# Pre-scan steps two attention slots later, and the scan's states and copy of B three words further on

## The chip, the cores and the metric

The kernel runs on one core of one Trainium2 chip. The metric is the device time of one execution in microseconds (us): the median of the runs, with the lowest and highest beside it. A profile belongs to one execution of its own.

## What is computed

`x` is `[4, 128, 32, 32]` f32: four images of 128 channels by 1024 pixels. Four residual layers follow each other, each with a group normalisation in front:

```python
x = x + L0(gn(x))   # attention: 4 heads of 32, 1024 x 1024 softmax, output projection and bias
x = x + L1(gn(x))   # 3x3 convolution of signs with signs, and one of products of three signs
x = x + L2(gn(x))   # 3x3 convolution of signs with ternary weights, scaled by channel
x = x + L3(gn(x))   # selective scan, below
```

```python
xs = layernorm(tokens) * ln_g + ln_b
xin, z = split(xs @ W_in)                       # 256 channels each
xin = silu(depthwise_conv(xin, 4 taps) + conv_b)
dbl = xin @ W_x                                 # 8 columns for dt, 16 of B, 16 of C
dt = softplus(dbl[..., :8] @ W_dt + b_dt)
h = exp(dt * A) * h + dt * B * xin              # 256 channels x 16 states, over 1024 tokens
y = sum(h * C, states) + xin * D_skip
out = (y * silu(z)) @ W_out
```

The layers do not mix images.

## The kernel before, in words

Each engine has a program of its own, in the order in which it is written, and engines wait for each other through counting semaphores. So what an engine has ahead of an instruction in its own order can hold that instruction up, whatever that is.

**Woven phases.** `phases_ag(j, i)` works off the attention of image j and, for image i = j - 1, the layers L1, L2 and all of L3 that comes before the scan (called hops). The attention is cut into 32 units (eight blocks of 128 query rows by four heads) and runs over 37 slots: in slot s TensorE makes the scores of unit s (four bf16 matmuls, L822 and L823), then the eight transposes of unit s - 2 (L841); VectorE takes the row maximum of unit s (L1133); ScalarE copies transposes out (L589) and takes the exponential of unit s with its row sums (L600). Score s waits for the exponential of unit s - 2. Every fourth slot, at 6, 10, ..., TensorE adds a P·V group for a block (64 matmuls, L852, and a transpose of the reciprocals, L865); in slots 12, 20, 28 and 36 the output projection (L870). VectorE takes reciprocals of the row sums in every fourth slot (L1143, waits for the exponential of the slot before) with their copy (L1147), and in slots 7, 11, ... two operations that scale the block (L1151, L1155).

**The table of hops.** `hops` (L230) lists each hop with the number of slots by which it moves on against the one ahead of it. In every slot each engine does its part of the attention first and then its parts of the slot's hops. The hops in order: the sign convolution `("l1", m)` in two halves (12 matmuls, L904), the ternary one `("l2", m)`, the statistics of a group norm (`mean`, `var`), layernorm (`centred`, `ln_var`, `ln_out`), the in-projection `("in", c, m)` (TensorE L922, copied out by VectorE L1230), the four taps of the depthwise convolution (VectorE L1237, L1240), `silu` (ScalarE L641), `dbl` (L930), `dt`, softplus (`soft_exp`, `soft_one`, `soft_err`, `soft_log`), the products for the scan (`step`: dt, and u = dt * xc on GpSimd for the first half of the channels, on VectorE for the second), and `bc_high` to `bc_parts`, which split B and C into bf16 parts (VectorE L1258). From `bc_parts` TensorE spreads C over the partitions at slot 33 (L950), behind the last exponential.

**Scan.** `phase_b(i, following)` works off 32 units (half of the channels, quad of states, tile). ScalarE makes the decay (L675), VectorE the input for three of four tiles (L1298) and the scan in two halves (L1325); GpSimd makes the input of the fourth tile (L496) from `b_copy`, a copy of B that ScalarE makes, and multiplies each state by C (L503), except the last, which VectorE does (L1358); TensorE sums over the states (L981). `gate_outputs` (L1309) takes each half of the channels out. Three buffers take turns as states: the two halves of `conv`, which held the depthwise convolution before, and part of `pre`:

```python
states = [conv[:, 0, :], conv[:, 1, :], pre[:, 0, TAPS - 1:TAPS - 1 + L]]
```

`TAPS` is 4, `L` is 1024. Tiles are laid out one behind the other in each partition.

**SyncE.** It stores dt and u to DRAM (L433) and loads them back eight times per half, replicated over partitions (L444); those of the first half also wait for the last row maximum.

**Order of the program.** The attention of image 0 alone; then, for images 0, 1 and 2, a woven phase with the attention of the next image, and the scan; then image 3's hops, part of them already in the scan of image 2, and its scan.

Of the kernel before, what the change touches and what calls it, by code (L numbers as in the profile page):

```python
# [15 lines left out]
ALU = mybir.AluOpType  # L16
# [4 lines left out]
L = H * W  # L21
# [61 lines left out]
def build(nc, x, pack, raw, out):  # L83
# [3 lines left out]
    with ExitStack() as ctx:  # L87
        def sb(name, shape, dt=F32):
            return ctx.enter_context(nc.sbuf_tensor(name, shape, dt))
# [60 lines left out]
        pre = sb("pre", [128, DHALVES, TAPS - 1 + L])  # L150
        conv = sb("conv", [128, DHALVES, L])
        gate = sb("gate", [128, DHALVES, L])
# [27 lines left out]
        db_u = t_buf  # L180
        b_copy = sb("b_copy", [128, L])
        states = [conv[:, 0, :], conv[:, 1, :], pre[:, 0, TAPS - 1:TAPS - 1 + L]]
# [34 lines left out]
        for counted in (prep_act, prep_pe, prep_dve, prep_pool, *parts_stored, stacked):  # L217
# [12 lines left out]
        hops = [  # L230
            ("l1_mean", 0), ("l1_products", 0), (("l1", 0), 0), (("l1", 1), 1), ("l2_mean", 1), (("l2", 0), 2), (("l2", 1), 1),
            ("mean", 2), ("var", 1), ("xs", 1), (("centred", 0), 0), (("centred", 1), 1), (("ln_var", 0), 1),
# [101 lines left out]
        def flat(banks):  # L334
            return banks[:, :, :].rearrange("p b n -> p (b n)")
# [138 lines left out]
        def _(pool):  # L474
# [11 lines left out]
            def phase_b(j, following):  # L486
                for n, key in enumerate(scan_units[:-1]):
                    hf, q, t = key
                    if t == 1:

                        if q == 0:
                            pool.wait_ge(replicated[hf * 4 + 3].sem, replicated[hf * 4 + 3].at(j, "u"))
                        pool.wait_ge(b_copied.sem, b_copied.at(j, (hf, q)))
                        if n >= 1:
                            pool.wait_ge(state_ready.sem, state_ready.at(j, (scan_units[n - 1], 1)))  # L495
                        pool.tensor_tensor(db_u[:, (n + 2) % 3, :], replica[:, hf, 1, 3, :], b_copy[:, :], ALU.mult).then_inc(pool_input_ready.sem, 1)  # L496
                    pool.wait_ge(state_ready.sem, state_ready.at(j, (key, 1)))
# [28 lines left out]
        def _(act):  # L526
# [136 lines left out]
            def phase_b(j, following):  # L663
                for n, key in enumerate(scan_units):
# [12 lines left out]
                    if t == 2:  # L677
                        act.wait_ge(input_ready.sem, input_ready.at(j, key))
                        if n > 2:
                            act.wait_ge(pool_input_ready.sem, pool_input_ready.at(j, scan_units[n - 3]))  # L680
                        act.activation(b_copy[:, :], flat(b_rep), ACT.Copy).then_inc(b_copied.sem, 1)  # L681
                    if following is not None:
# [791 lines left out]
```

## Time and profile before

| | us |
|---|---|
| median of 3 runs | 1060.16 |
| lowest, highest | 1057.81, 1060.64 |
| profiled execution, its own time | 1058.24 |
| its span | 1056.4 |
| TensorE busy in the span | 809.5 (77%) |
| VectorE busy | 818.8 (78%) |
| ScalarE busy | 617.7 (58%) |
| GpSimd busy | 378.6 (36%) |

The granted TensorE clock was 0.89 of full speed over the span. The span is what the profile covers, 1.8 us less than the execution's own time. Shares over the whole span mix two kinds of stretches, the woven phases and the scans, which have different limits; the rows below are therefore read stretch by stretch. The second woven phase lies from 389.50 to 512.60 us and its scan from 512.60 to 627.50.

### The profile page before, as it was taken

How to read it: one execution, taken by the hardware profiler on the slowest of the kernel's cores; microseconds unless marked ns; L12 is line 12 of the kernel's file. 1: busy time of each engine (PE TensorE's matmuls, PEld its weight loads, DVE VectorE, ACT ScalarE, POOL GpSimd, SP SyncE). 2: the span in 40 equal slices, each digit the busy share in tenths (PEclk: the TensorE clock that was granted, in tenths of full speed). 3: DMA queues.
4: the chain of work that ended last, by engine and by line, in shares of the span. 5: the costliest groups of instructions: out<-in, count | busy, mean ns of one | idle time of the engine just before them, and what ended most of it. 6: DMA issues, size and time to landing. Idle time of an engine off the chain costs nothing. (4 is left out here: it accounts for less than half of the span.)

```text
span 1056.4 us, 14202 instructions
## 1 busy us (share of the span) xinstructions
PE 809.5 (77%) x4796; PEld 370.8 (35%) x4796; DVE 818.8 (78%) x886; ACT 617.7 (58%) x979; POOL 378.6 (36%) x180
## 2 busy tenths in 40 slices
PE   4899989998577778999667779899677667536676
PEld 2465646555112125655311215565412112111111
DVE  0455455868999966679899986596899997789997
ACT  4677747687654527778664535868645442354442
POOL 0010000001688820001378860000177673038785
PEclk9599999999878899999888899999978888758888
DMA  4006100003700700001720340000640000073000
GB/s 199 20 31 157 35 20 2 2 2 139 280 16 30 171 26 1 2 1 42 274 104 30 88 102 20 2 2 1 239 160 1 0 0 20 0 266 132 1 0 20
DMA packets 24891, 69.66 MB, mean 66 GB/s; under 512 B 2416, under 2 KB 7024, under 8 KB 24560
## 3 DMA queue, kind: packets, MB, share of 16 engines
q1 hardware_dynamic: 24816, 68.71, 19.6%
q8 instruction: 41, 0.67, 0.3%
q14 instruction: 34, 0.28, 0.1%
HBM read 53.50 MB, written 15.20 MB: 65 GB/s over the span
## 5 line engine op out<-in xcount | busy, mean ns | idle before, releaser
L675 ACT ACTIVATE bank<-shared,minus_a 128x512 f32<-128x512 f32 x256 | 176.4, 691 | 195.6 <-DVE conv L1325 126.3
L981 PE MATMUL bank<-probs,par 128*32 128x512 f32 x512 | 227.6, 675 | 32.6 <-POOL probs L503 32.3
L503 POOL TENSOR_TENSOR probs<-conv,c_rep 128x1024 f32<-128x1024 f32 x84 | 197.7, 2358 | 104.7 <-DVE conv L1325 95.0
L1133 DVE TENSOR_REDUCE neg_max<-bank 128x1 f32<-128x1024 f32 x128 | 155.8, 1220 | 75.5 <-PE bank L819 47.4
L589 ACT ACTIVATE shared<-bank 128x512 f32<-128x512 f32 x256 | 139.7, 598 | 71.5 <-PE bank L841 71.0
L600 ACT ACTIVATE probs<-bank,neg_max 128x1024 f32<-128x1024 f32 x128 | 143.8, 1123 | 43.6 <-DVE neg_max L1133 41.6
L514 POOL TENSOR_TENSOR u<-dt,xc 128x1024 f32<-128x1024 f32 x4 | 10.8, 2699 | 433.7 <-DVE dt L1282 433.7
L841 PE MATMUL bank<-par,probs 128*128 128x128 f32 x1024 | 141.8, 283 | 9.0 <-ACT shared L589 8.7
L841 PEld LDWEIGHTS bank<-par,probs 128*128 128x128 f32 x1024 | 120.7, 145 | 59.9 <-issue 22.6
L1298 DVE TENSOR_TENSOR t_buf<-shared,bank 128x1024 f32<-128x1024 f32 x96 | 114.8, 1196 | 2.6 <-DMA shared<-scan_dram 2.3
L1325 DVE TENSOR_TENSOR_SCAN conv<-bank,conv,t_buf 128x512 f32<-128x512 f32 x88 | 112.5, 1279 | 4.9
L981 PEld LDWEIGHTS bank<-probs,par 128*32 128x32 f32 x512 | 46.3, 118 | 196.9 <-issue 110.2
L1325 DVE TENSOR_TENSOR_SCAN conv<-bank,t_buf 128x512 f32<-128x512 f32 x88 | 106.4, 1209 | 3.1 <-issue 0.2
L496 POOL TENSOR_TENSOR t_buf<-shared,b_copy 128x1024 f32<-128x1024 f32 x32 | 76.8, 2399 | 40.7 <-ACT b_copy L681 14.8
L957 PE MATMUL bank<-bc_parts,select 96*128 96x512 bf16 x64 | 23.8, 460 | 86.1 <-ACT b_copy L681 86.1
L503 POOL TENSOR_TENSOR probs<-pre,c_rep 128x1024 f32<-128x1024 f32 x40 | 80.3, 2008 | 7.1 <-DVE pre L1325 7.0
L822 PE MATMUL bank<-shared 128*128 128x512 bf16 x192 | 73.6, 383 | 3.1 <-ACT probs L600 2.0
L823 PE MATMUL bank<-shared 128*128 128x512 bf16 x192 | 73.5, 383 | 0.0
L852 PE MATMUL bank<-shared,v_t 128*32 128x128 f32 x2048 | 71.3, 279 | 0.0
L852 PEld LDWEIGHTS bank<-shared,v_t 128*32 128x32 f32 x2048 | 61.6, 112 | 7.2 <-issue 6.3
L1325 DVE TENSOR_TENSOR_SCAN pre<-bank,pre,t_buf 128x512 f32<-128x512 f32 x40 | 51.1, 1279 | 2.2
L1325 DVE TENSOR_TENSOR_SCAN pre<-bank,t_buf 128x512 f32<-128x512 f32 x40 | 48.2, 1206 | 1.5 <-issue 0.5
(176 smaller groups left out, 938.4 us busy)
## 6 DMA issues: line engine op xcount, KB each, us to landing
shared<-scan_dram SPq DMA_DIRECT2D x64, 512.0 KB, 7.5
shared<-parts_dram SPq DMA_DIRECT2D x48, 256.0 KB, 8.3
parts_dram<-bc_work SPq DMA_DIRECT2D x12, 384.0 KB, 2.6
scan_dram<-dt SPq DMA_DIRECT2D x8, 512.0 KB, 5.0
scan_dram<-u SPq DMA_DIRECT2D x8, 512.0 KB, 5.6
shared<-raw_dram SPq DMA_DIRECT2D x1, 3392.0 KB, 13.6
x_in<-x_dram SPq DMA_DIRECT2D x4, 512.0 KB, 6.4
out_dram<-u SPq DMA_DIRECT2D x4, 512.0 KB, 2.7
```

The lines of the kernel that those rows point to most:

```text
L496: pool.tensor_tensor(db_u[:, (n + 2) % 3, :], replica[:, hf, 1, 3, :], b_copy[:, :], ALU.mult).then_inc(pool_input_ready.sem, 1)
L503: pool.tensor_tensor(weighted[:, n % 3, :], states[n % 3], c_rep[:, q, :], ALU.mult).then_inc(weighted_ready.sem, 1)
L589: act.activation(probs_t[:, c % 2, h, 4 * g:4 * g + 4, :].rearrange("p c n -> p (c n)"), turn[:, g, :], ACT.Copy).then_inc(turn_taken.sem, 1)
L600: act.activation(probs[:, s % 3, :], flat(scores[s % 2]), ACT.Exp, bias=neg_max[:, s:s + 1], accum_out=row_sum[:, s:s + 1]).then_inc(probs ...
L675: act.activation(decay[(2 * n + m) % 3], replica[:, hf, 0, t, m * HALF:(m + 1) * HALF], ACT.Exp, scale=minus_a[:, tile * QUADS + q:tile * ...
L822: pe.matmul(scores[s % 2][:, m, :], q_main[:, h, rows], k_main[:, h, keys], start=True, stop=False)
L841: last = pe.transpose(turn[:, g, k * 128:(k + 1) * 128], probs[:, v % 3, (4 * g + k) * 128:(4 * g + k + 1) * 128], ident)
L852: last = pe.matmul(heads_out[h * DH:(h + 1) * DH, 0:128], v_t[:, k, h * DH:(h + 1) * DH], probs_t[:, c % 2, h, k, :], start=(k == 0), stop ...
L981: last = pe.matmul(y_acc[m][t * 32:(t + 1) * 32, :], sum_states, weighted[:, n % 3, m * HALF:(m + 1) * HALF], start=False, stop=(q == QUAD ...
L1133: dve.tensor_reduce(neg_max[:, s:s + 1], flat(scores[s % 2]), AX.X, ALU.max, negate=True).then_inc(max_ready.sem, 1)
L1298: dve.tensor_tensor(db_u[:, n % 3, :], replica[:, hf, 1, t, :], flat(b_rep), ALU.mult).then_inc(input_ready.sem, 1)
L1325: dve.tensor_tensor_scan(state[:, cols], decay[(2 * n + m) % 3], db_u[:, n % 3, cols], 0.0 if m == 0 else state[:, HALF - 1:HALF], ALU.mul ...
```

## The change

The hop `("l1", 0)` moves on by two slots instead of none, so that it and every hop after it in the table stand two slots later; `l1_mean` and `l1_products` stay. `conv` becomes a view that starts three words into a larger tile, and so does `b_copy`; GpSimd's product of `b_copy` with the replica names `b_copy` first. No instruction is added or left out. Line numbers of the changed kernel are two higher from that place on.

```diff
@@ -148,7 +148,9 @@
-        conv = sb("conv", [128, DHALVES, L])
+
+        conv_from_3 = sb("conv_from_3", [128, DHALVES, TAPS - 1 + L])
+        conv = conv_from_3[:, :, TAPS - 1:TAPS - 1 + L]
@@ -178,7 +180,7 @@
-        b_copy = sb("b_copy", [128, L])
+        b_copy = sb("b_copy", [128, TAPS - 1 + L])[:, TAPS - 1:TAPS - 1 + L]
@@ -228,7 +230,7 @@
-            ("l1_mean", 0), ("l1_products", 0), (("l1", 0), 0), (("l1", 1), 1), ("l2_mean", 1), (("l2", 0), 2), (("l2", 1), 1),
+            ("l1_mean", 0), ("l1_products", 0), (("l1", 0), 2), (("l1", 1), 1), ("l2_mean", 1), (("l2", 0), 2), (("l2", 1), 1),
@@ -493,7 +495,7 @@
-                        pool.tensor_tensor(db_u[:, (n + 2) % 3, :], replica[:, hf, 1, 3, :], b_copy[:, :], ALU.mult).then_inc(pool_input_ready.sem, 1)
+                        pool.tensor_tensor(db_u[:, (n + 2) % 3, :], b_copy, replica[:, hf, 1, 3, :], ALU.mult).then_inc(pool_input_ready.sem, 1)
@@ -678,7 +680,7 @@
-                        act.activation(b_copy[:, :], flat(b_rep), ACT.Copy).then_inc(b_copied.sem, 1)
+                        act.activation(b_copy, flat(b_rep), ACT.Copy).then_inc(b_copied.sem, 1)
```

On TensorE at the start of a woven phase (in the loop) the first sign convolution's half (L904: nine matmuls from `padded`, three from `triple`) stood ahead of score(2) (L822, L823) and the first transposes (L841). Before:

```order
L904 MATMUL bank<-padded,sign 128x512 [waits g_dve]
L904 MATMUL bank<-padded,sign 128x512 x8
L904 MATMUL bank<-triple,prod 128x512 x3
L898 REGISTER_ALU [waits g_act]
L904 MATMUL bank<-padded,sign 128x512 [waits g_dve]
...
L822 MATMUL bank<-shared 128x512 [waits probs_ready]
...
L841 MATMUL bank<-par,probs 128x128 [waits probs_ready,y_steps]
```

And now:

```order
L824 MATMUL bank<-shared 128x512 [waits probs_ready]
...
L843 MATMUL bank<-par,probs 128x128 [waits probs_ready,y_steps]
L843 MATMUL bank<-par,probs 128x128 x7
L895 ISA
L898 ISA [waits g_act]
L906 MATMUL bank<-padded,sign 128x512 [waits g_dve]
...
L824 MATMUL bank<-shared 128x512 [waits probs_ready]
```

Score(2) and the transposes of the first unit, with their waits for the first exponential and for the output of the scan before, now come ahead of the convolution, and another score stands between its halves.

On VectorE, between the layernorm's last operation (L1224) and the copies out of the in-projection (L1230, `pre` from TensorE's bank), before:

```order
L1224 TENSOR_SCALAR t_buf<-t_buf,par 128x1024 [waits g_dve]
...
L1133 TENSOR_REDUCE neg_max<-bank 128x1 [waits scores_ready]
L1132 REGISTER_ALU
L1133 TENSOR_REDUCE neg_max<-bank 128x1 [waits scores_ready]
L1228 REGISTER_ALU
L1230 COPY pre<-bank 128x512 [waits g_pe]
```

And now:

```order
L1226 TENSOR_SCALAR t_buf<-t_buf,par 128x1024 [waits g_dve]
...
L1135 TENSOR_REDUCE neg_max<-bank 128x1 [waits scores_ready]
...
L1153 COPY inv_cols<-bank 128x128 [waits heads_ready]
...
L1157 TENSOR_TENSOR attn<-bank,inv_cols 128x128 [waits heads_ready,heads_taken]
...
L1135 TENSOR_REDUCE neg_max<-bank 128x1 [waits scores_ready]
L1145 RECIPROCAL row_inv<-row_sum 128x4 [waits probs_ready]
...
L1149 COPY inv_rep<-row_inv 128x128 [waits heads_ready,inverse]
...
L1232 COPY pre<-bank 128x512 [waits g_pe]
```

The two operations that scale a block, the reciprocal with its wait for an exponential, and its copy now stand ahead of the first copy.

On TensorE at the hop after `silu`, the first `dbl` matmul (L930, from `xc`), before:

```order
L841 MATMUL bank<-par,probs 128x128 x3
L849 REGISTER_ALU [waits turn_taken]
L852 MATMUL bank<-shared,v_t 32x128 [waits heads_taken]
L852 MATMUL bank<-shared,v_t 32x128 x31
L864 REGISTER_ALU
L865 MATMUL bank<-par,inv_rep 128x128 [waits inverse]
...
L930 MATMUL bank<-xc,par 104x512 [waits g_act]
```

And now:

```order
L824 MATMUL bank<-shared 128x512 [waits probs_ready]
...
L843 MATMUL bank<-par,probs 128x128 [waits turn_taken]
L843 MATMUL bank<-par,probs 128x128 x3
L930 REGISTER_ALU
L931 REGISTER_ALU [waits g_dve]
L932 MATMUL bank<-xc,par 104x512 [waits g_act]
```

The P·V group (L852) and the transpose behind it (L865) no longer stand between the slot's transposes and `dbl`.

## Rows read from the trace of the kernel before

**Rows 1.** Busy table: stretch, us, PE, PEld, DVE, ACT, POOL (count), clock, DMA.

```profile
389.50:512.60 123.10, 111.42 (x1002) 68.77 (x1002) 85.07 (x114) 88.77 (x149) 2.65 (x1) 0.99 0.10 36
...
512.60:627.50 114.90, 76.86 (x177) 20.13 (x178) 110.38 (x98) 60.29 (x90) 92.37 (x43) 0.85 0.37 114
```

**Rows 2.** Groups by form: line, engine, operation, count, then busy us, mean ns.

```profile
L503 POOL TENSOR_TENSOR probs<-conv,c_rep 128x1024 f32<-128x1024 f32 x84 | 197.7, 2358 | 104.7 <-DVE conv L1325 95.0 <-PE bank L981 9.7
...
L503 POOL TENSOR_TENSOR probs<-pre,c_rep 128x1024 f32<-128x1024 f32 x40 | 80.3, 2008 | 7.1 <-DVE pre L1325 7.0
...
L496 POOL TENSOR_TENSOR t_buf<-shared,b_copy 128x1024 f32<-128x1024 f32 x32 | 76.8, 2399 | 40.7 <-ACT b_copy L681 14.8 <-DVE pre L1325 9.6 <-DVE conv L1325 8.0
...
L1325 DVE TENSOR_TENSOR_SCAN conv<-bank,conv,t_buf 128x512 f32<-128x512 f32 x88 | 112.5, 1279 | 4.9
...
L1325 DVE TENSOR_TENSOR_SCAN pre<-bank,pre,t_buf 128x512 f32<-128x512 f32 x40 | 51.1, 1279 | 2.2
```

**Rows 3.** Timeline (start us, duration us, instruction, idle before it), a scan's end.

```profile
371.16 2.35 POOL L496 TENSOR_TENSOR t_buf<-shared,b_copy 128x1024 f32<-128x1024 f32 x1 [0.93 <-DVE pre L1325]
...
375.42 2.35 POOL L503 TENSOR_TENSOR probs<-conv,c_rep 128x1024 f32<-128x1024 f32 x1
...
376.54 2.31 DVE L1358 TENSOR_TENSOR probs<-conv,c_rep 128x1024 f32<-128x1024 f32 x1 [0.22 <-DVE conv L1325]
```

**Rows 4.** Timeline of VectorE, `gate_outputs(0)` in the first and the last scan.

```profile
325.30 1.29 DVE L1309 TENSOR_TENSOR dt<-bank,gate 128x512 f32<-128x512 f32 x2 [0.78 <-PE bank L981]
...
995.98 1.29 DVE L1309 TENSOR_TENSOR dt<-bank,gate 128x512 f32<-128x512 f32 x2 [1.25 <-PE bank L981]
```

**Rows 5.** Timeline, front of the first, second and third woven phase.

```profile
141.27 2.16 PE L904 MATMUL bank<-padded,sign 128*128 128x512 bf16 x9 [0.60 <-DVE triple L1193]
...
142.38 1.11 ACT L600 ACTIVATE probs<-bank,neg_max 128x1024 f32<-128x1024 f32 x1 [2.65 <-DVE neg_max L1133]
...
394.86 2.16 PE L904 MATMUL bank<-padded,sign 128*128 128x512 bf16 x9 [0.90 <-DVE res L1200]
...
635.42 2.14 PE L904 MATMUL bank<-padded,sign 128*128 128x512 bf16 x9
...
636.33 1.28 DVE L1371 TENSOR_TENSOR u<-bank,res 128x512 f32<-128x512 f32 x2
```

**Rows 6.** Timeline of TensorE, second phase, the square's sum.

```profile
419.02 0.38 PE L889 MATMUL bank<-g_small,par 128*128 128x1 f32 x2 [1.08 <-ACT t_buf L617]
```

**Rows 7.** Timeline, second phase, layernorm to in-projection.

```profile
432.80 1.02 PE L915 MATMUL bank<-t_buf,par 128*128 128x512 f32 x2
...
437.64 1.95 PE L852 MATMUL bank<-shared,v_t 128*32 128x128 f32 x64
...
438.14 2.35 DVE L1133 TENSOR_REDUCE neg_max<-bank 128x1 f32<-128x1024 f32 x2
...
441.50 1.13 PE L922 MATMUL bank<-t_buf,par 128*128 128x512 f32 x2 [0.78 <-DVE pre L1230]
```

**Rows 8.** Timeline, second phase, silu and the first `dbl`.

```profile
467.63 2.19 ACT L641 ACTIVATE xc<-conv,par 128x1024 f32<-128x1024 f32 x2
...
468.84 1.72 PE L930 MATMUL bank<-xc,par 128*104 128x512 f32 x3 [0.41 <-ACT xc L641]
```

**Rows 9.** Timeline, end of the second phase.

```profile
500.62 1.27 DVE L1258 SCALAR_TENSOR_TENSOR bc_parts<-bc_work,par,t_buf 96x1024 bf16<-96x1024 bf16 x1
...
504.32 1.04 PE L950 MATMUL bank<-bc_parts,select 96*128 96x512 bf16 x4 [0.69 <-ACT probs L600]
...
512.62 1.21 DVE L1298 TENSOR_TENSOR t_buf<-shared,bank 128x1024 f32<-128x1024 f32 x1
```

**Rows 10.** Timeline, store of u; listing of line 444, the replica loads.

```profile
497.79 0.32 SPq L433 DMA_DIRECT2D scan_dram<-u  x1
...
L444 SPq DMA_DIRECT2D shared<-scan_dram x8: 565/604/1398, 503.1 to 508.5; - x8
...
DMA to landing us min/median/max: 3.6/7.8/9.8
```

## The prediction

> **What bounds the kernel now.** I read the busy table by stretch first [rows 1]. Its two stretches are one attention phase with the pre-scan steps of the image before woven in, and the scan that follows. In the phase TensorE is busy 111.42 of 123.10 us and VectorE 85.07, so TensorE sets the pace and is idle for only 11.7 us. In the scan VectorE is busy 110.38 of 114.90 us and GpSimd 92.37; VectorE sets the pace. The kernel has three woven phases (for images 0, 1 and 2 of the pre-scan steps) and four scans. The view of groups by form [rows 2] then gives GpSimd's price per operation, the timeline gives the waits around single hops [rows 3 to 9], and the listing of DMA issues the replicas [rows 10]. All waits below are read at one phase and taken for all three, except at the front, where the phases differ.
>
> The rows come from an execution of 1058.24 us; the median of the three runs is 1060.16. I sum against 1058.24 and add the 1.92 at the end. A change of 0.3%, about 3.2 us, is what can be told from none.
>
> **The move by three words.** No instruction is added. `conv` and `b_copy` start three words later, and in GpSimd's multiply of L496 the operands change places. GpSimd's product of a state with `c_rep` takes 2358 ns when the state is in `conv` (84 of them) and 2008 ns when it is in `pre` (40) [rows 2]: same line, operation and shape. The one thing I see that sets them apart is that `pre`'s state begins three words into its tile, and `conv`'s at a multiple of eight words, as `c_rep` does. After the change all the states are off that multiple, and so is `b_copy`; I take 0.35 us off 84 + 32 operations. The nearest rows bound each at 0 and 0.39 (2399 less 2008). VectorE's scans take 1279 ns in either place [rows 2], so nothing is put down for VectorE, or for ScalarE, whose rows show no such pair.
>
> Little of that is on the path, since GpSimd has 22 us to spare in a scan. Two places count. At the end of a scan VectorE's last product [rows 3] starts at 376.54 and takes 2.31 us, though a product of the same shape takes 1.21 at 512.62 [rows 9], with GpSimd idle; it ends about 1.1 us after the GpSimd product that began at 375.42 and ran for 2.35. So VectorE's own work appears to be held until GpSimd stops. Of the three GpSimd operations that end there two get shorter by 0.35: 0.7 us earlier, four times, is 2.8 us; the bounds are 0 and 4 x 1.10 = 4.4. In the middle of a scan `gate_outputs(0)` waits for TensorE's sum over the last GpSimd product of the first half [rows 4]: four waits, the first 0.78 and the last 1.25, 3.3 us together. GpSimd works without a pause there over more than three shortened operations, over 1.05 us, so the three smaller waits go, and nearly all of the last: 3.3. Together **-6.1 us**, bounds 0 and -7.7.
>
> The Trainium skill speaks against this, in "GPSIMD Engine Reference", section "3.1 Elementwise — side-by-side cycle accounting": it puts about 2.6 cycles for an element of `tensor_tensor` down to two input streams that take turns at one read port, a floor that has no address in it. The rows have two prices for one shape, so the floor is not the whole of it here; by the page alone this term would be 0 and the sum 6.1 higher (the third rival).
>
> **The hops two slots later.** `("l1", 0)` now advances the slot by two, so each hop from there on stands behind two more slots of attention on every engine. All instructions stay; I count only who waits.
>
> *Front.* TensorE's second sign convolution waits 0.90 us for `res`, at 394.86 [rows 5]; now a score and eight transposes stand between the two. That saves 0.9 in each phase. But the first convolution gives way to score(2) and the transposes, and what these wait for is late twice. In the first phase the convolution ran from 141.27; score(2) must wait for exp(0), which ends at 142.38 + 1.11 = 143.49, a loss of 2.2. In the third it ran from 635.42; the transposes wait for the outputs of the image before, 636.33 + 1.28 = 637.61, with a score in between, four matmuls at the pace of the nine at 141.27 (2.16 / 9 = 0.24 each, an estimate of 0.9 together), a loss of 1.3. Net 2.2 + 1.3 - 2.7 = **+0.8**.
>
> *Mean and variance.* TensorE waits 1.08 us for the square [rows 6]. The P·V group of slot 10 now stands close ahead of it; ScalarE however has the same queue of exp and transposes to take, so the square ends as much later. I take 0; the other bound is -1.1 in each phase.
>
> *Layernorm to in-projection.* From the last variance matmul (432.80) to the second in-projection (441.50) 8.7 us go by [rows 7], the P·V group at 437.64 with its 1.95 among them, and the second projection still waits 0.78 for VectorE's copy. The P·V group is thus cover: VectorE is in two row maxima until 438.14 + 2.35 = 440.5 and could not have copied earlier. After the change P·V stands ahead of 432.80, and VectorE has the reciprocal (which waits for an exp of the slot before) and its copy ahead of the first copy `pre`. So the 8.7 us stay and 1.95 of work falls out of them: **+2.0 in each phase**, bounds 0 (the wait for the reciprocal does not bind, and the copy comes as much earlier) and 2.0.
>
> *Silu.* ScalarE, its table loaded, makes `xc` from 467.63 to 469.8 [rows 8]. TensorE does a P·V group until then, and its first `dbl` matmul waits only 0.41 at 468.84. In slot 24 there is no P·V group: the order shows the transposes directly ahead of `dbl`. The cover of 1.95 is gone: **+2.0**, bounds 0.4 less (ScalarE's table load may come sooner) and 2.0.
>
> *The end of the phase.* `bc_parts` is made from 500.62 [rows 9], and the spreading of C, which needs it, starts only at 504.32, released by the last exp. From there to the scan's first input at 512.62 stands a chain of 8.3 us. Now VectorE makes `bc_parts` one hop before that spreading, behind the last row maximum, two operations for `attn`, two of the softplus, the reciprocal and its copy. Three of these have the full width; at `bc_parts`' own 1.27 they take 3.8 us after the row maximum, the small ones some more, against the 1.1 of an exp (as at 142.38): 2.7 late and over. The last row maxima in turn come sooner, by one or two such operations (1.3 to 2.5 us) that no longer stand ahead of them. I take **+1.5**, bounds 0.5 and 2.5. What is queued behind the waiting TensorE is the last transposes, P·V and output projection, hence the whole 8.3. SyncE's stores of dt and u and the eight replica loads move along; they are the second rival.
>
> **Sum.** 0.8 + 3 x (2.0 + 2.0 + 1.5) = 17.3; less 6.1 is +11.2. 1058.24 + 11.2 = 1069.4, and on the median **1071.4 us**.
>
> **Rivals.** *First, faster.* In the phase only TensorE's work counts, and the P·V groups that leave two waits go into others. Then the front saves its 2.7 us, the variance 3.3 and GpSimd 6.1: 1058.24 - 12.1 + 1.92 = 1048.1. For it: TensorE has only 11.7 us of idle time [rows 1], and 5.5 more is half as much again. Against: at both places where P·V leaves, TensorE waits already (0.78 and 0.41). It decides if the copy `pre` and `xc` come over 1.5 us earlier against TensorE's queue. Chance 0.22.
>
> *Second, the replicas.* If the attention gets no longer but its steps come two slots later, 2 x 123.1/37 = 6.7 us, the store of u starts not at 497.79 but at 504.5 [rows 10]. Loads of the same size land in 3.6 to 7.8 us (minimum and median). The eight replicas need that store: from 508.1 instead of 503.1, and by the median the first lands at 515.9, against a scan start of 512.62: +3.3 in each phase, 1058.24 + 9.9 - 6.1 + 1.92 = 1064.0; by the minimum nothing, 1054.1. Against: the attention has to be no longer for it. Chance 0.15.
>
> *Third, GpSimd gets no faster*, as the page has it, or since something else than the start of the operand makes the 2.0 of `pre`: the change does not do what it says. 1058.24 + 17.3 + 1.92 = 1077.5. For it: only one buffer shows the lower price. Chance 0.15.
>
> **Numbers.** The forecast has 0.48, with 1061 to 1081 as its own range: the lower end with the small bounds of the three places, the upper with the tail at 2.5 and no gain on GpSimd. The range 1050 to 1081 leaves out the faster half of the first rival and the far ends. Faster: the first rival and a little of the second, 0.24. Same: most of the second and the lower edge of the forecast, 0.14. Slower: the rest, 0.62.
>
> **What would show it.** On GpSimd L503 would have one price near 2.0 us for all states, and the L496 product of `b_copy` likewise; VectorE's last product would stay above 1.2 but end 0.7 earlier; the middle wait of `gate_outputs` would be gone. In the phase, TensorE's wait at the second sign convolution would be gone; the wait at the first `dbl` would be 2.0 longer, the second in-projection would stand 8.7 us behind the last variance matmul with no P·V group between, and the spreading of C would be released by `bc_parts` and not by the exp. A phase of 123 us or less would make the forecast wrong; so would a GpSimd price of 2.35.

## The result, and the profile after

The changed kernel takes 1082.89 us (1081.47 to 1085.62) against 1059.37 for the kernel before (1057.81 to 1060.64; the 1060.16 of the prediction is the median of three of its four runs), a ratio of 1.0226 with an interval of 1.0200 to 1.0252: some 23.5 us slower. The forecast was slower, 1071.4, and the range ended at 1081.0. So the direction was right, the size (11.2) half of what came, and the time lies 1.9 us outside the range.

Where did the time go? The table of busy times by stretch answers first. Its columns are: the stretch; its length; busy time and instructions of PE, PEld, DVE, ACT and POOL; mean granted clock; DMA share; GB/s. A woven phase is cut from the start of the sign products (`pair`, VectorE) to the first scan input, a scan from there to the last gating. First the kernel before: three phases, each followed by its scan; the last row is the scan of image 3.

```profile
139.76:264.39 124.63, 112.30 (x1007) 69.42 (x1004) 88.88 (x119) 91.21 (x153) 2.66 (x1) 0.99 0.09 31
...
264.39:383.97 119.58, 83.73 (x192) 21.29 (x192) 112.74 (x100) 61.65 (x92) 92.33 (x43) 0.84 0.35 110
...
385.18:512.62 127.44, 112.94 (x1006) 69.15 (x1004) 88.82 (x120) 90.00 (x151) 2.65 (x1) 0.99 0.10 35
...
512.62:632.63 120.01, 81.71 (x192) 21.48 (x192) 112.83 (x100) 62.62 (x93) 92.37 (x43) 0.86 0.36 109
...
633.84:758.69 124.85, 112.45 (x1006) 69.98 (x1004) 88.91 (x120) 90.23 (x151) 2.76 (x1) 0.99 0.10 36
...
758.69:885.74 127.05, 83.20 (x212) 22.67 (x212) 120.56 (x107) 59.73 (x85) 88.92 (x39) 0.81 0.14 53
...
936.43:1049.87 113.44, 75.65 (x154) 16.47 (x154) 106.76 (x91) 52.49 (x73) 87.23 (x39) 0.82 0.19 72
```

The same of the changed kernel:

```profile
138.45:277.81 139.36, 117.50 (x998) 73.89 (x1004) 88.48 (x118) 91.46 (x153) 2.65 (x1) 0.93 0.09 34
...
277.81:394.78 116.97, 80.22 (x191) 20.78 (x192) 111.50 (x100) 61.65 (x92) 82.08 (x43) 0.85 0.36 105
...
395.99:530.62 134.63, 113.48 (x997) 70.97 (x1004) 88.42 (x120) 89.89 (x151) 2.65 (x1) 0.96 0.10 37
...
530.62:647.60 116.98, 79.72 (x191) 21.00 (x192) 111.51 (x100) 62.54 (x93) 82.08 (x43) 0.85 0.37 107
...
648.81:787.00 138.19, 118.40 (x997) 73.30 (x1004) 88.40 (x120) 90.56 (x151) 2.74 (x1) 0.93 0.10 35
...
787.00:911.14 124.14, 81.69 (x211) 22.37 (x212) 119.13 (x107) 59.82 (x85) 78.79 (x39) 0.82 0.14 51
...
962.91:1074.02 111.11, 74.26 (x154) 15.94 (x154) 106.27 (x92) 52.30 (x72) 77.03 (x39) 0.84 0.18 70
```

The phases went from 124.63, 127.44 and 124.85 to 139.36, 134.63 and 138.19 us, **35.3 us longer** together. The four scans went from 119.58, 120.01, 127.05 and 113.44 to 116.97, 116.98, 124.14 and 111.11, **10.9 us shorter**. Beside them the pre-scan steps of image 3, which stand alone, took 1.1 more (50.69 to 51.77), and the first phase began 1.3 earlier. 35.3 - 10.9 + 1.1 - 1.3 = 24.2, the difference of the spans (1080.6 and 1056.4).

The phases' 35.3 have two parts, and the rows hold both. Length less PE's busy time is PE's idle time: 12.3, 14.5 and 12.4 before, 21.9, 21.2 and 19.8 after, 23.6 more. The rest, 11.7, is PE being busy for longer with the same matmuls (the program has the same ones; the counts differ by records that the traces lack): 112.30 to 117.50 in the first phase, 112.45 to 118.40 in the third, but only 112.94 to 113.48 in the second. The granted clock stands beside it: 0.99 in all three before, 0.93, 0.96 and 0.93 after.

The timeline of TensorE in the changed kernel shows both parts at work (start us, duration us, instruction, and in brackets the idle time ahead of it with its releaser). The first seven rows are the first phase at the in-projections, the next two the same place in the second phase, then the first `dbl` and, in the last three, the end of the second phase.

```profile
195.48 1.12 PE L924 MATMUL bank<-t_buf,par 128*128 128x512 f32 x2 [0.57 <-DVE t_buf L1226]
...
199.22 1.12 PE L924 MATMUL bank<-t_buf,par 128*128 128x512 f32 x2 [2.61 <-DVE pre L1232]
...
200.18 0.38 PE L824 MATMUL bank<-shared 128*128 128x512 bf16 x1
...
200.76 0.63 PE L824 MATMUL bank<-shared 128*128 128x512 bf16 x1
...
201.61 1.91 PE L843 MATMUL bank<-par,probs 128*128 128x128 f32 x8
...
204.45 0.38 PE L824 MATMUL bank<-shared 128*128 128x512 bf16 x1
...
205.32 1.04 PE L843 MATMUL bank<-par,probs 128*128 128x128 f32 x8
...
454.98 1.12 PE L924 MATMUL bank<-t_buf,par 128*128 128x512 f32 x2 [2.61 <-DVE pre L1232]
...
456.81 1.04 PE L843 MATMUL bank<-par,probs 128*128 128x128 f32 x8
...
484.77 2.14 PE L932 MATMUL bank<-xc,par 128*104 128x512 f32 x4 [2.56 <-ACT xc L643]
...
520.16 1.89 PE L952 MATMUL bank<-bc_parts,select 96*128 96x512 bf16 x4 [3.33 <-DVE bc_parts L1260]
...
521.84 1.92 PE L843 MATMUL bank<-par,probs 128*128 128x128 f32 x8
...
529.49 0.70 PE L872 MATMUL bank<-attn,par 128*128 128x256 f32 x2
```

The second in-projection waits 2.61 us for the copy `pre` where it waited 0.78 [rows 7]; the first `dbl` waits 2.56 for `xc` instead of 0.41 [rows 8] (the row there ends with the stretch that was asked for; its four matmuls take 2.14, as here); the spreading of C waits 3.33 for `bc_parts` instead of 0.69 for an exp [rows 9]. Behind the first of these waits, in the first phase, eight transposes take 1.91 us at 201.61; four microseconds later, at 205.32, the same eight take 1.04, and behind the same wait in the second phase (456.81) 1.04 too. That is TensorE at the lower of its two clock levels, 1.2 instead of 2.4 GHz: the granted clock is 0.50 from 201.2 to 203.3 us, and 1.00 from 204.5 to 206.3. At the end of the second phase the spreading takes 1.89 and the transposes behind it 1.92; from the spreading to the scan's first input 530.62 - 520.16 = 10.5 us go by, 8.3 before.

The groups by form of the changed kernel (busy us, mean ns, idle time ahead; `conv_from` is the tile `conv_from_3`, in which `conv` lies):

```profile
L505 POOL TENSOR_TENSOR probs<-conv_from,c_rep 128x1024 f32<-128x1024 f32 x84 | 168.0, 2003 | 121.5 <-DVE conv_from L1327 101.5 <-PE bank L983 20.1
...
L505 POOL TENSOR_TENSOR probs<-pre,c_rep 128x1024 f32<-128x1024 f32 x40 | 80.4, 2009 | 14.8 <-DVE pre L1327 12.0 <-PE bank L983 2.7
...
L498 POOL TENSOR_TENSOR t_buf<-b_copy,shared 128x1024 f32<-128x1024 f32 x32 | 65.5, 2048 | 45.2 <-ACT b_copy L683 18.4 <-DVE pre L1327 9.9 <-DVE conv_from L1327 8.7
...
L1311 DVE TENSOR_TENSOR dt<-bank,gate 128x512 f32<-128x512 f32 x16 | 10.2, 681 | 7.7 <-PE bank L983 7.6
...
L1360 DVE TENSOR_TENSOR probs<-conv_from,c_rep 128x1024 f32<-128x1024 f32 x4 | 7.4, 1842 | 0.5 <-DVE conv_from L1327 0.4
```

GpSimd's product of a state in `conv` fell from 2358 to 2003 ns, that of `b_copy` from 2399 to 2048 [rows 2], and VectorE's last product of a scan from 2.36 to 1.84 us on average. The idle time ahead of `gate_outputs` fell to 7.7 us, from 12.0.

### The profile page after: what moved, and what is told of

The parts are those of the page before. It is cut to its first block and busy times, and to the rows that moved or that the text cites. A ratio compares the mean times of both kernels' runs of the same rounds, so it can differ in the third digit from the quotient of the medians.

```text
span 1080.6 us, 14171 instructions
## 1 busy us (share of the span) xinstructions
PE 811.1 (75%) x4765; PEld 377.8 (35%) x4796; DVE 813.0 (75%) x886; ACT 618.1 (57%) x979; POOL 337.7 (31%) x180
## 5 line engine op out<-in xcount | busy, mean ns | idle before, releaser
L983 PE MATMUL bank<-probs,par 128*32 128x512 f32 x512 | 222.9, 662 | 19.2 <-POOL probs L505 18.0
L505 POOL TENSOR_TENSOR probs<-conv_from,c_rep 128x1024 f32<-128x1024 f32 x84 | 168.0, 2003 | 121.5 <-DVE conv_from L1327 101.5
L516 POOL TENSOR_TENSOR u<-dt,xc 128x1024 f32<-128x1024 f32 x4 | 10.8, 2690 | 471.1 <-DVE dt L1284 471.1
L843 PE MATMUL bank<-par,probs 128*128 128x128 f32 x1024 | 147.2, 291 | 9.0 <-ACT shared L591 7.3
L843 PEld LDWEIGHTS bank<-par,probs 128*128 128x128 f32 x1024 | 126.7, 150 | 60.2 <-issue 24.4
L1327 DVE TENSOR_TENSOR_SCAN conv_from<-bank,conv_from,t_buf 128x512 f32<-128x512 f32 x88 | 112.6, 1279 | 4.6
L1327 DVE TENSOR_TENSOR_SCAN conv_from<-bank,t_buf 128x512 f32<-128x512 f32 x88 | 106.2, 1206 | 2.5
L498 POOL TENSOR_TENSOR t_buf<-b_copy,shared 128x1024 f32<-128x1024 f32 x32 | 65.5, 2048 | 45.2 <-ACT b_copy L683 18.4
L825 PE MATMUL bank<-shared 128*128 128x512 bf16 x189 | 75.0, 397 | 2.7 <-issue 1.6
L824 PE MATMUL bank<-shared 128*128 128x512 bf16 x168 | 66.9, 398 | 12.4 <-ACT probs L602 9.6
## 6 DMA issues: line engine op xcount, KB each, us to landing
shared<-raw_dram SPq DMA_DIRECT2D x1, 3392.0 KB, 13.8
```

What stands on the lines that cost most here:

```text
L505: pool.tensor_tensor(weighted[:, n % 3, :], states[n % 3], c_rep[:, q, :], ALU.mult).then_inc(weighted_ready.sem, 1)
L824: pe.matmul(scores[s % 2][:, m, :], q_main[:, h, rows], k_main[:, h, keys], start=True, stop=False)
L825: last = pe.matmul(scores[s % 2][:, m, :], q_rest[:, h, rows], k_rest[:, h, keys], start=False, stop=True)
L843: last = pe.transpose(turn[:, g, k * 128:(k + 1) * 128], probs[:, v % 3, (4 * g + k) * 128:(4 * g + k + 1) * 128], ident)
L983: last = pe.matmul(y_acc[m][t * 32:(t + 1) * 32, :], sum_states, weighted[:, n % 3, m * HALF:(m + 1) * HALF], start=False, stop=(q == QUAD ...
L1327: dve.tensor_tensor_scan(state[:, cols], decay[(2 * n + m) % 3], db_u[:, n % 3, cols], 0.0 if m == 0 else state[:, HALF - 1:HALF], ALU.mul ...
```

## The experiments

After the two traces the theory had three parts: the words speed the scans up and do nothing else; the slots lose where a P·V group no longer covers a wait; and TensorE's clock falls after the longer waits and makes the loss larger.

### The two halves of the change apart

The slots alone (the kernel before with this line):

```diff
-  (("l1", 0), 0), (("l1", 1), 1)
+  (("l1", 0), 2), (("l1", 1), 1)
```

> Only the two slots, with conv and b_copy where they were. Comparing the two traces phase by phase, the three woven phases got 14.7, 7.2 and 13.3 us longer (35.2 together), the four scans 2.6, 3.0, 2.9 and 2.4 us shorter (10.9). Theory: the two halves of the change add up, so the shift alone is 10.9 us slower than the changed kernel, near 1094 us, and its scans are those of the kernel before. Rival: the states' new place also slows ScalarE or VectorE in the woven phases, so that part of the 35 us is the words' doing; then the shift alone takes less than 1094, and its phases are shorter than 139.4, 134.6 and 138.2 us.

Measured: 1088.1 us (1087.65 to 1090.21), ratio 1.0275 (1.0241 to 1.0308). The scans are near those of before (119.56, 119.57, 126.11 and 112.57 us, 2.3 shorter in all), the first two phases as in the changed kernel (139.36 and 135.05), but the third took 135.52 instead of 138.19, with 114.96 us of PE busy instead of 118.40 at a clock of 0.95 instead of 0.93. Against the changed kernel the scans are 8.6 us longer, the phases 2.3 and image 3's steps 1.0 shorter, hence 5.2 us between the two and not 10.9. By this pair of kernels the words are worth 8.6 us in the scans. The rival, that the words lengthen the phases, has only that third phase for it, and there TensorE's pace (3.4 us of busy time) accounts for the 2.7.

The words alone (the changed kernel with that line as it was):

> Only the three words, with the hops in the slots that they had before. Theory: woven phases as before (124.6, 127.4, 124.9 us), scans shorter by 10.9 us together: about 1048.5 us, faster than both kernels. By the prediction's own term it would be 1053 (6.1 less). Rival: the words also lengthen the woven phases; then more than 1050 us.

Measured: **1050.21 us** (1048.01 to 1051.40), ratio 0.9907 (0.9873 to 0.9941): the fastest kernel here, ahead of both. Its first two phases and scans by stretch:

```profile
139.44:265.69 126.25, 113.32 (x999) 70.41 (x1004) 88.89 (x118) 91.13 (x153) 2.65 (x1) 0.97 0.09 31
...
265.69:382.69 117.00, 79.75 (x191) 20.92 (x192) 111.53 (x101) 61.52 (x92) 82.09 (x43) 0.84 0.35 113
...
383.89:512.88 128.99, 113.79 (x998) 69.91 (x1004) 88.97 (x120) 90.00 (x151) 2.66 (x1) 0.97 0.10 34
...
512.88:630.74 117.86, 81.04 (x191) 21.43 (x192) 111.61 (x101) 62.54 (x93) 82.09 (x43) 0.84 0.37 111
```

The scans are 2.6 and 2.2 us shorter than before, and all four 10.7. The phases are 1.6 longer, with PE busy up by 0.9 to 1.0 and the clock at 0.97, and the third was 1.6 shorter (123.24) at 1.00. In the last run below, with other places, the three are 124.69, 125.95 and 124.90 at 0.99, 1.00 and 0.99: the phases follow the clock, not the words.

### The end given back

```diff
-  (("dt", 0, 0), 1), (("dt", 0, 1), 1)
+  (("dt", 0, 0), 0), (("dt", 0, 1), 0)
```

> The changed kernel, but the two slots are given back at the dt projections, so that softplus, steps and bc_parts stand where they stood before. Theory: what the end of a phase lost goes away: 2.3 us of waits (the one for bc_parts was 3.33 us) and 2.2 us more from the spreading of C to the scan's first input, where TensorE ran at about half its pace after that wait: 4.5 us in each of three phases, near 1069 us. Rival: the last waits are only passed on to the softplus hops, now close behind the dt projections: 1 to 2 us in each phase, 1077 to 1080 us.

Measured: 1089.51 us (1087.29 to 1091.72), ratio 1.0274 (1.0240 to 1.0308): 6.6 us slower than the changed kernel, and outside what either theory expected. TensorE's rows of the first phase:

```profile
233.74 3.44 PE L932 MATMUL bank<-xc,par 128*104 128x512 f32 x4 [2.56 <-ACT xc L643]
...
237.96 1.10 PE L932 MATMUL bank<-xc,par 128*104 128x512 f32 x2 [0.78 <-DVE bc_work L1245]
...
242.45 1.12 PE L940 MATMUL bank<-bc_work,par 8*128 8x512 f32 x2 [0.79 <-DVE bc_work L1245]
...
244.41 2.07 PE L940 MATMUL bank<-bc_work,par 8*128 8x512 f32 x2 [0.84 <-DVE conv_from L1265]
...
247.33 2.07 PE L940 MATMUL bank<-bc_work,par 8*128 8x512 f32 x2 [0.84 <-DVE conv_from L1265]
...
272.98 1.04 PE L952 MATMUL bank<-bc_parts,select 96*128 96x512 bf16 x4 [0.69 <-ACT probs L602]
```

The end did what was expected: the spreading of C (272.98) waits 0.69 for an exp, and the first scan input follows 8.3 us later. But behind the wait of 2.56 at `dbl` there now come four more, of 0.78, 0.79, 0.84 and 0.84, within 14 us; the changed kernel has two of them, 0.79 and 0.84. Between them rows are at the lower clock level: two of the `dt` projections (L940) take 1.12 at 242.45 and 2.07 at 244.41. Idle time in the phase came to 21.6 us (140.77 less 119.17), as in the changed kernel with 21.9, and PE was busy for 119.17, 119.08 and 114.26 us in the three phases. So the wait was moved and not removed: over the three phases PE was idle for 63.1 us against 62.8, and busy for 352.5 against 349.4. The rest of the 9.3 us between the two profiled executions (1091.72 and 1082.38) lies outside the phases: the four scans are 4.9 longer and the first phase begins 2.1 later, for which no run gives a cause, and image 3's steps are 1.0 shorter.

### The waits filled with work

```diff
+  def fill(j, c, count):
+      if is_last(j):
+          return
+      pe.wait_ge(heads_taken.sem, heads_taken.at(j + 1, (c, "attn")))
+      for _ in range(count):
+          pe.matmul(heads_out[:, 256:512], p("w_in")[:, 0:C], p("w_qkv")[:, 0:256], start=True, stop=True)
...
+  fill(j, 2, 5)   ahead of the second in-projection's wait
+  fill(j, 4, 5)   ahead of the first dbl's wait
+  fill(i, 6, 5)   ahead of the wait for bc_parts
```

> The changed kernel with work added: five matmuls of 256 columns, whose result nobody reads, put on TensorE into each of three waits of a woven phase (second in-projection 2.61 us, first dbl 2.56 us, bc_parts 3.33 us). Each set takes about 1.5 to 2.2 us, less than the wait. Theory: the granted clock falls after such waits, and that costs 5.2 and 6.0 us of TensorE time in the first and third phase and 2 us at each end; with the waits mostly filled the clock stays up, and 15 matmuls more make the kernel faster: 1068 to 1076 us. Rival: the clock falls by itself or for other reasons, and the added work is hidden or in the way: 1082 to 1087 us.

Measured: 1069.92 us (1069.64 to 1070.58), ratio 1.0095 (1.0064 to 1.0127): with 45 matmuls added (15 in each phase) the kernel is 13 us faster than the changed one. The three phases by stretch:

```profile
139.87:274.17 134.30, 118.73 (x1026) 76.27 (x1034) 88.38 (x118) 91.14 (x153) 2.64 (x1) 0.97 0.08 27
...
393.12:526.13 133.01, 117.58 (x1025) 75.39 (x1034) 88.35 (x120) 90.00 (x151) 2.65 (x1) 0.99 0.09 31
...
645.37:775.61 130.24, 115.88 (x1025) 74.52 (x1034) 88.20 (x120) 90.00 (x151) 2.75 (x1) 1.00 0.09 32
```

TensorE is busy for longer in all, since it does more, yet the phases are 5.1, 1.6 and 8.0 us shorter, most where the clock had fallen most; it stands at 0.97, 0.99 and 1.00. TensorE's rows at the place where the changed kernel waited 2.61 us (L879 is the added work; the profile counts each f32 matmul as two):

```profile
196.89 1.12 PE L933 MATMUL bank<-t_buf,par 128*128 128x512 f32 x2 [0.57 <-DVE t_buf L1238]
...
198.55 2.42 PE L879 MATMUL bank<-par 128*128 128x256 f32 x10 [0.53 <-DVE attn L1169]
...
200.81 1.02 PE L933 MATMUL bank<-t_buf,par 128*128 128x512 f32 x2
...
201.67 0.38 PE L824 MATMUL bank<-shared 128*128 128x512 bf16 x1
```

No wait is left ahead of the in-projection at 200.81, and the score behind it runs at the full pace, 0.38. The added matmuls take 7.07 us in each phase; without them TensorE was busy for 111.7, 110.5 and 108.8 us, some 18 us less in all than in the changed kernel and no more than in the kernel before. The time in which it did none of the kernel's own work, idle or filling, hardly differs (66.6 and 62.8 us). This is the run that shows the clock as a cause: the edit changes little but TensorE's idle time, and no other engine's work.

### One place at a time

Each of these starts from the words alone (1050.2 us) and delays one group of hops by two slots, given back behind it (the last group reaches to the end of the phase).

```diff
  norm_only
-  ("mean", 2) ... (("in", 3, 0), 2)
+  ("mean", 4) ... (("in", 3, 0), 0)
  silu_only
-  (("in", 3, 0), 2) ... (("dt", 0, 0), 1), (("dt", 0, 1), 1)
+  (("in", 3, 0), 4) ... (("dt", 0, 0), 0), (("dt", 0, 1), 0)
  tail_only
-  (("dt", 0, 0), 1)
+  (("dt", 0, 0), 3)
```

> The kernel with the words alone (1050.2 us), with only the hops from the group norm's mean to the third in-projection two slots later (mean in slot 9, the second in-projection in slot 16, the last ones and silu where they stood). Theory: the wait of the second in-projection goes from 0.78 to 2.6 us, as P·V no longer stands in front of it, and 0.3 to 0.6 more at the exps around it: 2.4 us in each of three phases, 7 us, near 1057.5 us, and up to 10 more where the clock falls after it. Rival: between in-projections and silu there is slack that takes it up: under 1053 us.

Measured: 1072.60 us (1069.17 to 1075.54), ratio 1.0116 (1.0079 to 1.0153). The second in-projection waited 2.60 us, as expected; the hops pressed together behind it added a wait of 2.93 for the copy of `gate`, which was not. The first phase grew by 7.9 us to 134.12, with 3.6 of it PE busy (116.87 against 113.32) at a clock of 0.94. There was no slack behind, and the time is 5 us above the 1067.5 that the expectation allowed for wait and clock together.

> The kernel with the words alone, with only the last in-projection, silu and dbl two slots later (silu in slot 23, the first dbl in slot 24) and the dt projections in slot 25. Theory: the first dbl waits 2.6 us instead of 0.41, since slot 24 has no P·V group: 2.1 us in each of three phases, near 1056.5 us, plus the waits of the dt projections, now close behind, of some 1.5 us in each: 1061 us; more where the clock falls. Rival: the table load comes earlier and xc with it: under 1053 us.

Measured: 1073.66 us (1068.80 to 1078.38), ratio 1.0122 (1.0068 to 1.0177). The first `dbl` waited 2.56 us, as expected, and the `dt` projections 0.78 to 0.84 each as in the kernel with the end given back. The time is 12.7 us over the 1061 that the waits would give; the phases' clock was 0.94, 0.94 and 0.95. In its profiled execution (1078.17) the three phases had 12.0 us more of idle time than with the words alone, near the 10.8 expected, and 13.8 more of PE busy.

> The kernel with the words alone, with only the hops from the dt projections on two slots later (bc_parts in slot 32). Theory: the spreading of C waits 3.3 us for bc_parts instead of 0.69 for the exp, 2.3 us net, and TensorE runs at half its pace behind it for 2.2 us: 7 us by the wait alone (1057), 13 with the clock (1063.5). Rival: the half pace there came from the waits ahead, at norm and silu, and not from this one; then 8.3 us from the spreading to the scan's first input as before, and 1057.

Measured: 1062.43 us (1059.37 to 1064.22), ratio 1.0024 (1.0007 to 1.0041). The end of the second phase, from TensorE's spreading to VectorE's first scan input:

```profile
508.85 1.89 PE L952 MATMUL bank<-bc_parts,select 96*128 96x512 bf16 x4 [3.33 <-DVE bc_parts L1260]
...
519.47 1.21 DVE L1300 TENSOR_TENSOR t_buf<-shared,bank 128x1024 f32<-128x1024 f32 x1
```

The wait is 3.33, the spreading runs at the lower level (1.89), and 10.6 us go by to the first input, with the waits at norm and silu as before. So the half pace at the end comes from the end's own wait, and the rival falls. The three losses against the words alone (22.4, 23.4 and 12.2 us) add up to far more than the 32.7 of the changed kernel: the hops pressed together behind the first two groups add waits of their own, so these kernels show where the waits are and not what each costs in the change.

### Four slots instead of two

```diff
-  (("l1", 0), 2)
+  (("l1", 0), 4)
```

> The changed kernel, shifted by four slots instead of two, so that P·V groups and reciprocals, which come every fourth slot, stand to the hops as they did before the change. Theory (a hop loses where P·V no longer covers it): the second in-projection and the first dbl wait 0.78 and 0.41 us again, 4 to 5 us in each phase less than with two slots, and the clock holds; the end is worse, since the spreading of C moves from slot 33 to 35, behind the last P·V group: by 3 to 8 us in each phase. Sum between 1068 and 1090 us; it is the waits at the two hops that decide, not the sum. Rival (lateness as such costs, not the place against P·V): both waits stay at 2 us or more.

Measured: 1056.28 us (1051.78 to 1060.35), ratio 0.9973 (0.9951 to 0.9995), faster than the sum expected. TensorE's rows of the first phase at the second in-projection and at the first `dbl`:

```profile
200.61 1.12 PE L924 MATMUL bank<-t_buf,par 128*128 128x512 f32 x2 [0.78 <-DVE pre L1232]
...
227.95 2.15 PE L932 MATMUL bank<-xc,par 128*104 128x512 f32 x4 [0.41 <-ACT xc L643]
```

0.78 and 0.41, the waits of the kernel before to the hundredth, with hops that stand two slots *later* than in the changed kernel. It is the place against the attention's work of every fourth slot that costs, not the lateness. That work is P·V on TensorE, and on VectorE the reciprocals and the scaling of a block, which move along; no run parts the two. The end was cheaper than feared: the phases took 128.04, 129.18 and 127.73 us. Still 6 us are lost against the words alone.

### The end given back, with two waits filled

The edit joins those of the end given back and of the waits filled, without the filling at the end.

> The kernel with the tail given back (1089.5 us, slower than expected by 20), with five matmuls of 256 columns, whose result nobody reads, in the wait of the second in-projection and in that of the first dbl. In that kernel four waits of 0.8 us follow the wait of 2.56 us at dbl, and the granted clock falls there in all three phases (0.92, 0.93, 0.96). Theory: the row of waits behind one another is what brings the clock down, and that is where the 20 us went: with the long ones filled the phases come to 129 to 133 us each, the whole to 1062 to 1070 us. Rival: it is the dt waits themselves and what queues behind them; then filling two other waits changes less than 8 us: 1081 us or more.

Measured: 1079.78 us (1079.05 to 1080.83), ratio 1.0189 (1.0163 to 1.0214), 9.7 us faster than without the filling, and between the two theories. The long wait at `dbl` shrank to 0.40 and the clock rose to 0.95, 0.95 and 0.97; but one or two of the later `dt` projections in each phase still ran at the lower level (1.9 to 2.07 us instead of 1.12), behind waits of 0.8. Without the added matmuls PE was busy for 10.1 us less in the three phases, and the scans are 3.4 shorter. So the clock is a cause of the 20 us, and the long waits alone are not; the `dt` waits that were left, which no run filled, are a likely part of the rest.

### Where the two operands of GpSimd begin

Three kernels with the words alone and other places (`conv` as a tile with rows of L + 4, L + 12 and L + 11 words):

```diff
-  conv = conv_from_3[:, :, TAPS - 1:TAPS - 1 + L]
+  conv = conv_from[:, :, 1:1 + L]     halves at 1 and 5 (mod 8); b_copy at 2
+  conv = conv_from[:, :, 8:8 + L]     halves at 0 and 4; b_copy at 0
+  conv = conv_from[:, :, 7:7 + L]     halves at 7 and 2; b_copy at 1
```

> The kernel with the words alone, with other places: the two halves of conv begin 1 and 5 words past a multiple of eight words, b_copy 2 words, c_rep and the replicas on a multiple. Theory (two operands that begin at the same word of eight get in each other's way, any other place does not): GpSimd's product takes 2.0 us for both halves and for b_copy. Rival (only three words, or six, do): 2.35 us at some of 1, 5 and 2.

GpSimd's groups by form (`conv_from` is the state, `b_copy` the copy of B):

```profile
L505 POOL TENSOR_TENSOR probs<-conv_from,c_rep 128x1024 f32<-128x1024 f32 x84 | 197.2, 2351 | 110.2 <-DVE conv_from L1327 102.1 <-PE bank L983 8.0
...
L498 POOL TENSOR_TENSOR t_buf<-b_copy,shared 128x1024 f32<-128x1024 f32 x32 | 65.6, 2049 | 40.6 <-ACT b_copy L683 14.9 <-DVE pre L1327 8.9 <-DVE conv_from L1327 8.0
```

The theory fell: 1 and 5 words are dear, 2 is cheap. The kernel took 1055.57 us.

> As the run before, but the halves of conv begin 8 and 4 words past a multiple of eight, and b_copy on a multiple, so that of its change only the order of the two operands is left. Theory: 2.35 us for the half at 8, 2.0 us for the half at 4, 2.40 us for b_copy. Rivals: the order of the operands made b_copy's product faster, then 2.05 us; or what counts is being past the tile's start at all, then 2.0 us at 8; or a distance of four words still costs, then 2.35 us at 4.

```profile
L505 POOL TENSOR_TENSOR probs<-conv_from,c_rep 128x1024 f32<-128x1024 f32 x84 | 197.8, 2360 | 105.1 <-DVE conv_from L1327 97.4 <-PE bank L983 7.3
...
L498 POOL TENSOR_TENSOR t_buf<-b_copy,shared 128x1024 f32<-128x1024 f32 x32 | 76.9, 2402 | 40.7 <-ACT b_copy L683 14.9 <-DVE pre L1327 9.6 <-DVE conv_from L1327 8.0
```

8 and 4 words are dear, where the theory had 4 cheap, and the order of the operands does nothing (2402 ns against 2399 before). The kernel took 1057.47 us. With 3 and 6 words, which the change itself has, a new theory fitted all: the product is dear if both operands begin in the same half of their group of four words.

> The kernel with the words alone, with the halves of conv beginning 7 and 2 words past a multiple of eight and b_copy 1 word. So far a state or copy at 2, 3 or 6 words takes 2.0 us against an operand on the multiple, and one at 0, 1, 4 or 5 takes 2.35 to 2.40. Theory: what decides is whether the two operands begin in different halves, of two words each, of their group of four words. It expects 2.0 us for both halves of conv (7 and 2) and 2.40 or a little less for b_copy (1), and with b_copy dear and conv cheap some 1051 to 1055 us. Rival (being off by an odd or a small number that happens to work): 2.35 us at 7, or 2.0 us at 1.

```profile
L505 POOL TENSOR_TENSOR probs<-conv_from,c_rep 128x1024 f32<-128x1024 f32 x84 | 167.9, 2002 | 120.3 <-DVE conv_from L1327 109.7 <-PE bank L983 10.7
...
L498 POOL TENSOR_TENSOR t_buf<-b_copy,shared 128x1024 f32<-128x1024 f32 x32 | 76.6, 2392 | 45.6 <-ACT b_copy L683 18.4 <-DVE pre L1327 10.0 <-DVE conv_from L1327 8.8
```

As foretold: 7 and 2 cheap, 1 dear; 1052.99 us. The places are counted from the tiles' starts; that the tiles themselves begin on a multiple of four words fits all eight places, and was not read anywhere. That goes for the prediction's "multiple of eight words" too. One operand began at its tile's start in every case, so two operands that both begin in the second half were not tried. Each of these three times is a single run.

## Why the prediction was right and wrong, point by point

**GpSimd and the words: right in kind, too small in size.** The price fell to 2.0 us in all but a few of the 116 operations (the longest take 2.5 instead of 2.9), and both places on the path moved as described: `gate_outputs` waits 4.3 us less in all (12.0 before, 7.7 after) and VectorE's last product is shorter by 2.0 in all, 6.3 against the 6.1 summed. The scans nevertheless gained 10.9, of which the shift alone, in a kernel of its own, had 2.3. VectorE's idle time in them fell by 6.4 us and its busy time by 4.5; the sum had the two largest stops and left out the small waits of the scan's halves and VectorE's other operations that GpSimd held up. The trace before had both prices of GpSimd's product side by side [rows 2], and they were a better guide than the floor of the Trainium skill ("GPSIMD Engine Reference", section "3.1 Elementwise — side-by-side cycle accounting"): with that floor as the whole of it the words would have saved nothing, and the words alone saved 0.93% (0.59 to 1.27).

**The front: right.** TensorE's waits there changed by +1.4, -1.4 and +0.6 in the three phases, +0.6 together against +0.8.

**Norm to in-projection and silu: right.** 0.78 became 0.57 and 2.61, +2.4 against the +2.0 taken; 0.42 became 2.56, +2.1 against +2.0. In the first phase the second in-projection stands 8.8 us behind the last variance matmul with no P·V between them, where the prediction had 8.7. The runs of one place at a time show both waits, and four slots, where P·V covers them again, take both away.

**Small waits: left out.** Mean and variance rose by 0.3 where 0 was taken, and a score among the in-projections waits 1.10 for an exp that was not late before (0.7 net, in each phase). Neither was in the sum.

**The end: right in kind, too small.** `bc_parts` did become what the spreading waits for. The waits of the end grew by 2.3 instead of 1.5 (2.9 to 5.2, of which 3.33 for `bc_parts`). And the prediction took the 8.3 us behind the spreading as fixed, "hence the whole 8.3"; they became 10.5, since TensorE ran through them at its lower level.

**The step that failed: TensorE's pace.** The prediction priced each wait as the time that it lasts and kept all matmuls at the durations of before, with the granted clock at 0.99 in its rows. Behind the longer waits the clock fell, and TensorE needed 11.7 us more for the same matmuls. That is the largest term that was missing. Idle time was +23.6 where the sum had +17.3, the scans -10.9 where it had -6.1; the two misses nearly cancel, so the terms that were there come to 12.7 and near the forecast's 11.2. That nearness is luck. The clock's 11.7 carried the time past the range.

**The rivals.** The first (P·V fills other waits) fell: idle time rose by 23.6 us. The second (the replicas) did not come to bear: what released the scan's start was the attention's last `x_res`, ending at 530.22 + 0.48, after which the first input came at once. The third fell with GpSimd's 2.0 us.

**What stays open.** Why the clock fell in the first and third phase and hardly in the second, with the same waits at the same places, is not shown; in the run of the silu hops alone four executions spread from 1068.8 to 1078.4 us. And of the 10.9 us of the scans 4.6 are seen only as sums of VectorE's small waits and held-up operations, and why the shift alone has shorter scans is not shown.

## What to carry to other kernels

When two streams of work are woven on an in-order engine, a step's place against the periodic work of the other stream (here every fourth slot) can matter more than how early or late it is: move by whole periods (four slots lost 6 us here, two lost 33), or check for each wait which work lay ahead of it as cover. Where TensorE bounds a stretch at a granted clock near 1, price a new wait at more than its length, since the matmuls behind it may run at half the pace; here the idle time grew by 23.6 us, and the pace cost 11.7 more. When a change has two parts, sum and test them apart: the one part was worth about 10 us, and the sum of both hid it.

## What the runs showed of the hardware

GpSimd's product of two f32 operands (128 x 1024) takes 2.00 to 2.05 us on average if they begin in different halves of their groups of four words and 2.35 to 2.40 if in the same half. That is the rule that fits: places 2, 3, 6 and 7 (mod 8), counted from the tile's start, against an operand at 0 were cheap, 0, 1, 4 and 5 dear; no other pairs were run, and no address was read. The order of the operands did not matter.

Work that nobody needs made a kernel faster: 45 added matmuls took 13 us off, since TensorE fell to its lower clock level less often behind its waits (granted clock 0.97, 0.99 and 1.00 in the three phases, 0.93, 0.96 and 0.93 without).
